# Shifting the SBUF addresses of TensorE operands against each other in a four-layer fp32 kernel

**Profiler page.** One profiled execution on the slowest core, in us unless ns is written; L12 is line 12 of the kernel. 1 busy time (PEld: TensorE's weight loads), 2 busy tenths in 40 slices (PEclk: granted clock), 3 DMA queues, 4 the chain that ended last, 5 costly groups with the idle time before them and its releaser, 6 DMA issues.

```text
span 1021.7 us, 16274 instructions
## 1 busy us (share of the span) xinstructions
PE 1006.3 (98%) x5715; PEld 802.2 (79%) x5738; DVE 694.7 (68%) x1371; ACT 597.0 (58%) x953; POOL 282.3 (28%) x444
## 2 busy tenths in 40 slices
PE   9999999999999999999999999999999999999996
PEld 6887888876555555578888888888888999999996
DVE  6757555538999998768777775677724566666662
ACT  6776788747898999874333354211204466666662
POOL 1022222124655553110000034100010144455542
PEclk9999999999999999999999999999999999999998
DMA  6693666522001000201121333302053688888863
GB/s 231 243 338 115 186 185 195 170 73 85 21 21 33 22 21 1 81 36 63 52 73 51 105 124 94 119 11 83 1 198 116 220 228 230 225 243 251 239 154 48
DMA packets 50339, 127.29 MB, mean 125 GB/s; under 512 B 5856, under 2 KB 9952, under 8 KB 49504
## 3 DMA queue, kind: packets, MB, share of 16 engines
q1 hardware_dynamic: 39248, 97.79, 28.6%
q0 software_dynamic: 10448, 27.58, 11.6%
q10 hardware_dynamic: 576, 1.05, 0.3%
HBM read 98.02 MB, written 28.38 MB: 124 GB/s over the span
## 4 chain that ended last, share of the span: by engine, by line
PE 72%; DVE 1%; issue 0%; ACT 0%; POOL 0%; DVEq 0%; ACTq 0%
PE bank L56 17%; PE bank L57 17%; PE bank L58 17%; PE bank L1486 9%; PE bank L1507 5%; PE bank L2444 1%; PE bank L1498 1%; PE bank L1567 1%; PE bank L1585 1%; PE bank L1516 1%; PE bank L1554 0%; PE bank L2431 0%; PE bank L2414 0%; PE bank L2415 0%; PE bank L1610 0%
## 5 line engine op out<-in xcount | busy, mean ns | idle before, releaser
L1486 PE MATMUL bank<-w,f_qT 128*128 128x512 bf16 x496 | 116.0, 379 | 1.5 <-DVE f_h L1782 0.6
L2266 POOL DMA_INDIRECT out<-e_y,scatter_idx x32 | 69.0, 2157 | 109.4 <-ACT e_y L2373 89.5
L1486 PEld LDWEIGHTS bank<-w,f_qT 128*128 128x128 bf16 x512 | 48.5, 98 | 51.3 <-issue 1.0
L2249 POOL DMA_INDIRECT e_xg<-xn_rows,gather_idx x32 | 32.1, 1004 | 162.3 <-DVE gather_idx L2652 96.7
L2304 ACT ACTIVATE s_m_h<-s_mid 128x512 fp32r<-128x512 f32 (+1 forms) x24 | 15.2, 632 | 105.1 <-DVE s_mid L2662 59.1
L2770 DVE TENSOR_TENSOR e_mid<-bank,e_sil 128x256 f32<-128x256 f32 (+1 forms) x47 | 19.8, 420 | 59.2 <-ACT e_sil L2343 58.2
L1507 PE MATMUL bank<-w,f_q2T 128*128 128x512 bf16 x249 | 57.3, 379 | 0.7 <-ACT f_q2T L1212 0.3
L1782 DVE SCALAR_TENSOR_TENSOR f_h<-bank,f_columns,f_sg 128x512 f32<-128x512 f32 x64 | 47.9, 749 | 10.9 <-PE bank L1486 5.3
L56 PE MATMUL bank<-e_xT_h,e_wg_h 128*128 128x256 f32 (+1 forms) x192 | 55.1, 287 | 0.0
L57 PE MATMUL bank<-e_xT_l,e_wu_h 128*128 128x256 f32 (+1 forms) x192 | 54.1, 282 | 0.0
L58 PE MATMUL bank<-e_xT_h,e_wu_l 128*128 128x256 f32 (+1 forms) x192 | 54.0, 281 | 0.0
(11 more groups left out here) (466 smaller groups left out, 3302.3 us busy)
## 6 DMA issues: line engine op xcount, KB each, us to landing
wraw<-in_wffn SPq DMA_DIRECT2D x48, 512.0 KB, 4.0
e_raw_g<-in_ew_gate SPq DMA_DIRECT2D x16, 704.0 KB
e_raw_u<-in_ew_up SPq DMA_DIRECT2D x16, 704.0 KB
e_raw_d<-in_ew_down SPq DMA_DIRECT2D x16, 512.0 KB
sorted_y<-e_y SPq DMA_DIRECT2D x19, 256.0 KB
x_rows<-rows SPq DMA_DIRECT2D x16, 256.0 KB, 2.0
xn_rows<-a_work SPq DMA_DIRECT2D x16, 256.0 KB, 2.0
s_raw<-x_rows SPq DMA_DIRECT2D x16, 256.0 KB, 2.6
```

The lines of the kernel that those rows point to most:

```text
L1486: ins = pe.matmul(bank[c % 2][:, :], qT[t % 2][:, k * P:(k + 1) * P], w_gv(k, col + c * 512), start=(k == 0), stop=(k == KD - 1))
L2249: gp.indirect_dma_start(xg[t][u][:, :], None, g.xn_dram, bass.IndirectOffsetOnAxis(g.gather_idx[:, slot:slot + 1], 0)).then_inc(e_arrived[ ...
L2266: gp.indirect_dma_start(io["out"], bass.IndirectOffsetOnAxis(g.scatter_idx[:, slot:slot + 1], 0), e_y[t][u][:, :], None, compute_op=ALU.ad ...
```

**Starting point.**

| what | value |
|---|---|
| median time | 1022.94 us (1022.52 to 1023.36, 2 runs) |
| the profiled execution: its time, its span | 1023.38 us, 1021.7 us |
| TensorE matmuls busy | 1006.3 us, 98% of the span, 5715 instructions |
| TensorE stationary loads busy (beside matmuls) | 802.2 us, 79%, 5738 instructions |
| VectorE, ScalarE, GpSimd busy | 694.7, 597.0, 282.3 us (68%, 58%, 28%) |
| granted TensorE clock, mean | 0.997 |
| chain of work that ended last | TensorE 72%, VectorE 1%, others about 0% |
| its lines | `mm3` L56, L57, L58 17% each; bf16 feed-forward L1486 9%, L1507 5% |

**Computes.**

```python
x = x + experts0(layernorm(x), tokens, ctx, ctx, ctx)   # 4 experts, chosen by token id; each is silu(x Wg) * (x Wu) Wd with ctx as weights
x = x + ffn0(layernorm(x), norm_w, w_gv, w_out)         # ternary weights, 8-bit activations, silu gate, 512 -> 2048 -> 512
x = x + attention(layernorm(x), ctx, Wq, Wg, bg, Wkv, Wo)  # linear attention: q, k through a feature map, sum of k v, sigmoid gate
x = x + moe(layernorm(x), gate_w, w_gate, w_up, w_down, sw_gate, sw_up, sw_down)  # 16 experts of 352, 4 per token, plus a shared one of 704
```

**Modification.** Three places move. `even` grows by 64 bytes, so that everything that is allocated behind the constants stands 64 bytes further on modulo 256 (`wkv`, `xT`, the rows, the queries, and what later reuses these places). `ctx` goes 32 bytes past its lined-up residue. The split rows `x_h`, `x_l` of the first block go 96 bytes past it. What is placed by `w3_at` (the ternary weights, later `wq`, `wg`, `wo` and the weights that reuse their places) stays where it was.

```diff
     g.wscale = sb("wscale", [P, 2], fp32)
-    g.even = sb("even", [P, 8], fp32)
+    g.even = sb("even", [P, 24], fp32)
@@ class Cursor
-    def line_up(self):
-        self.at = line_up(self.at)
+    def line_up(self, past=0):
+        self.at = line_up(self.at) + past
@@ front_experts0
         xn = low.some(2, "e0_xn", [P, D], fp32)
-        low.line_up()
+        low.line_up(96)
         x_h, x_l = low.some(2, "e0_x_h", [P, KD, P], f32r), low.some(2, "e0_x_l", [P, KD, P], f32r)
@@ program
             before = nc.sbuf_base
-            keep(contexts, "even_ctx", [P, (line_up(before) - before) // 4], fp32)
-            g.ctx_at = line_up(before)
+            g.ctx_at = line_up(before) + 32
+            keep(contexts, "even_ctx", [P, (g.ctx_at - before) // 4], fp32)
```

**Estimate beforehand.** TensorE was taken to bound the kernel, its matmuls busy 98% of the span. About 19 us of further collision on 1022.94 us gave likeliest 1042 us, between 1018 and 1074; possible bf16 cost of 10 us was left out.

**After the run.** Slower: a run takes 0.66% more time than it did.

The changed kernel takes 1029.99 us (1029.89 to 1030.08) against 1022.94 us: a ratio of 1.0066, 95% interval 1.0050 to 1.0083. It is slower by 7 us, where 19 us were forecast. The span of the profiled execution is 1028.4 us against 1021.7 us, and the program issues the same instructions in the same order on every engine.

What follows compares the result with a forecast made beforehand.

Steps and rivals of the forecast that it cites:

- the time could move only through the step between matmuls: Whole kernel: no instruction changes, so time moves only if the step between matmuls depends on where the two operands stand.
- an fp32r matmul pays about 13 ns more than a bf16 one: 512-column split products: steps of 0.227 us against 0.214 for bf16, taken as the cost of swapping weights, which stays.
- The rival: Split products: the 13 ns are a collision from equal residues; separating removes up to 23 us, 1000 us; over 2% faster 0.07.
- the bound: About 1800 separated split matmuls: the collision costs at most once more the load's 13 ns each, 23 us.
- the further collision: About 1800 split matmuls with separated residues: the load collides with the moving stream, likeliest about 19 us more.
- the bf16 matmuls might suffer too: Bf16 stage, about 770 matmuls given 64 bytes between operands: if they suffer too, another 10 us on top.
- the routed experts stay as they are: Routed experts: they keep equal residues on nearly all their products; no added time was counted for them.

**Why the prediction had the way right and the size wrong.**

The measured slowdown, 1022.94 to 1029.99 us, comes from the distance, modulo 256 bytes, between the moving and the stationary operand of the 512-column fp32r matmuls. With all operands moved by 64 bytes together the kernel took 1023.12 us, as before; with only the first stage's operands brought back to one residue it took 1027.07 us and that stage's 3 us were gone.

*That the time could move only through the step between matmuls: right.* The order of the instructions did not change, and the mean steps account for the time: seven products that were pulled apart cost 6.8 us more (the rise of each mean step times the number of its matmuls), and the attention's output projection, whose own addresses did not change, 0.5 us; a wait of TensorE for VectorE in the first stage gave 0.6 us back.

*That an fp32r matmul pays about 13 ns more than a bf16 one whatever the place, and that equal residues are the best place: held at every distance tried.* Equal residues give means of 227 to 230 ns; distances of 32, 96, 128, 160, 192 and 224 give 232 to 234 ns, 64 gives 229 to 230 ns. The rival, that the surplus is a collision of equal residues, would have needed a step below 227. Two things in this step are weaker than they were put. The surplus is 11 ns (227 less 216): the bf16 step of 214 was worked out with a record of 0.39 us, while a bf16 record lasts 0.38. With 11 ns the bound would have been 20 us in place of 23. And that the stationary load causes it was argued and is not shown by any run here. No row of the kernel before decided between this reading and the rival, so that the time moved the way that was forecast is in part luck.

*That the further collision costs about as much as the load does already, some 10 ns in each of 1800 matmuls, 19 us: this is the step that failed.* It cost 6.8 us / 1800 = 3.8 ns on average. Two things made it small. About 576 of them (queries, shared gate and up) ended at a distance of 64, which costs 1.0 to 1.6 ns; I had taken every unequal distance for the same. The rest paid 3.4 to 5.9 ns, a third to a half of what I allowed. No row of the kernel before could price a distance, since all its split products of this width had equal residues except a few small ones; a bound was used as if it were a likely value. The mechanism that was named, a collision of the load with the stream beside it, is not shown either: with only the low part of one stationary operand moved by 64 bytes, the longest step (234.8 ns) was that of the matmul that used the part, and the one beside which it was loaded took 228.8 ns. What in the engine or the memory causes the delay stays open.

*That the bf16 matmuls might suffer too: they did not.* Their mean step was 216 ns before and after the change, and 216 ns again with the tiles behind the constants moved by 128 or by 192 bytes in place of 64. Their stationary load took 98 ns, where that of the fp32r products took 188 ns (kernel before):

```profile
L1486 PEld LDWEIGHTS bank<-w,f_qT 128*128 128x128 bf16 x512 | 48.5, 98 | 51.3 <-issue 1.0 <-DVE f_h L1782 0.6
...
L57 PEld LDWEIGHTS bank<-s_wd_l,s_m_h 128*128 128x128 f32 x80 | 15.0, 188 | 3.1
```

The Trainium skill, "TensorE: Matmul & The Clock Gate", section "Weight-path perf modes — Fast Weight Load (FWL) and DoubleRow", says that loads of 128 weights go faster where the type is not FP32; the two durations agree with that, and that the fast load is why bf16 is spared was not tried.

*That the routed experts stay as they are: nearly.* They were 0.3 us longer from their first matmul to their last.

**What to carry to other kernels.**

Where TensorE is busy for the whole span with split fp32 products, the placement of the two operands is worth checking: here equal residues modulo 256, for every product of a row, were the fastest, and 128 and 192 did equally well. When a change touches only addresses, take the step from the starts of successive records, group by group; here the step of the shared down product grew by 3% while its mean record grew by 1% (389 to 394 ns) and the busy share of TensorE stood at 98% and 99%. Where no row prices an effect, let a bound of it widen the range and not set the likeliest value.

**What the runs showed of the hardware that was not expected.**

The sign of the distance counts. A distance, moving less stationary, of 64 gave steps of 229 to 230 ns and one of 192 gave 233 ns, where equal residues gave 227 to 230. Products changed roles: when the tiles behind the constants moved 192 bytes in place of 64, the queries went from 230.1 to 233.3 ns and the gate from 233.3 to 229.8.

What a matmul costs seems to depend also on the ones before it. The attention's output projection had the same two addresses (both at residue 128) before and after the change. Its mean step was 226.9 ns before, 229.6 ns behind products with unequal residues, and 226.9 ns again with all operands moved together. The twelve steps of one tile after the change, by the starts of its records, were 234, 231, 233, 236, 224, 231, 236, 228, 233, 231, 226 and 226 ns: it falls into the short step only at its end, and other tiles do so after three to ten matmuls. With only the low part of one stationary operand of the shared down product moved, the two matmuls of each triple that do not use it rose as well, from 227 to 228.6 and 228.8 ns. So a product at a good distance can pay when its neighbours stand badly, and this is the 0.5 us above. It is not so everywhere: the fifth gate and up column of the shared expert, at equal residues behind four columns that had been pulled apart, kept 227.5 ns, whether the four stood at 64 or at 192. What makes the difference stays open.

The Trainium skill, "TensorE: Matmul & The Clock Gate", section "Step-by-step: what each phase is for", gives TensorE two independent read ports of SBUF, one for the moving operand and one for the load. If independent meant that their addresses could not matter, the measurements differ: the step of the shared down product went from 227.2 to 233.1 ns by address alone. Whether the delay lies in the ports, in the memory behind them or elsewhere stays open. With one part of one stationary operand moved, the long step was that of the matmul that used the part (234.8 ns) and not of the one during which it was loaded (228.8 ns).
